# Attention with conditioned layer norms: how the row sums of the exponentials are split between POOL and PE in iterations 11 to 14

### What is the reference?

```python
h = _sln(hidden, w, ln_g, ln_b, Wg, bg, Wb, bb)            # conditioned layer norm
qkv = (h @ Wqkv.T + bqkv).reshape(B, N, num_heads, hd, 3)
energy = jnp.einsum('bhqd,bhkd->bhqk', q, k)
att = jax.nn.softmax(energy, axis=-1) / D ** 0.5           # needs the sum over k of exp(...)
out = jnp.einsum('bhqk,bhkd->bhqd', att, v)
out = out @ Wp.T + bp
h1 = out + hidden
return _sln(h1, w, ln_g, ln_b, Wg, bg, Wb, bb) + h1
```

### What was edited?

It acts in the 16 heads of iterations 11 to 14. In the first half of each head POOL makes the second addition too (slab 1 into slab 3, once DVE's addition and its own first are there), and PE sums slab 3 alone. In the second half POOL still makes one addition and PE sums the slabs 5 and 7. The counts of `pair_added` go from 2 to 3 a head, and the waits of PE and ACT follow: ACT may write slab 1 again once POOL's second addition has read it, where it waited for PE's sum.

```diff
@@ chain_sum (PE) @@
-                slabs = [SUM_SLOT[h]] if near else [SUM_SLOT[h] - 2, SUM_SLOT[h]]
+                slabs = [SUM_SLOT[h]] if near or h == 0 else [SUM_SLOT[h] - 2, SUM_SLOT[h]]
                 for n, slab in enumerate(slabs):
                     if near:
                         pe.wait_ge(pair_added, 16 * g + 4 * s + 2 * h + 2)
+                    elif h == 0:
+                        pe.wait_ge(pair_added, 12 * g + 3 * s + FIRST_BARE + 2)
                     elif n == 0:
-                        pe.wait_ge(slab_added, 8 * g + 2 * s + h + 1)
+                        pe.wait_ge(slab_added, 8 * g + 2 * s + 2)
                     else:
-                        pe.wait_ge(pair_added, 8 * g + 2 * s + 2 * FIRST_BARE + h + 1)
+                        pe.wait_ge(pair_added, 12 * g + 3 * s + FIRST_BARE + 3)
@@ exps (ACT) @@
                 if paired and not chained and k % 4 == 1:
-                    freed, count = sum_done, 2 * v + half + 1
+                    freed, count = (sum_done, 2 * v + 2) if half else (pair_added, 3 * v + FIRST_BARE + 2)
                 elif paired and not chained and k % 4 == 2:
-                    freed, count = pair_added, 2 * v + 2 * FIRST_BARE + half + 1
+                    freed, count = pair_added, 3 * v + FIRST_BARE + 1 + 2 * half
@@ pair_add (POOL) @@
-                if j % 2 and not near:
+                if j == 3 and not near:
                     return
                 if j % 2:
                     pool.wait_ge(slab_added, 8 * g + 2 * s + h + 1)
-                    pool.wait_ge(pair_added, total + j)
+                    pool.wait_ge(pair_added, total + j if near else 12 * g + 3 * s + FIRST_BARE + 1)
```

### What does the profiler show before the change?

How to read it: one execution, slowest core, us unless ns; L and a number is a source line. 1 busy time by engine, 2 the same in 40 slices (tenths; PEclk the granted TensorE clock), 3 DMA queues, 4 the chain that set the end, 5 groups by cost and what they waited for, 6 DMA issues and landing times.

```text
span 1367.0 us, 33449 instructions
## 1 busy us (share of the span) xinstructions
PE 1296.2 (95%) x10244; PEld 907.2 (66%) x10244; DVE 1054.9 (77%) x1754; ACT 701.5 (51%) x1374; POOL 1030.2 (75%) x641
## 2 busy tenths in 40 slices
PE   7898999999999999999999999999999999999993
PEld 4787776767676767677676767767655565655662
DVE  5334788888888888888787978888887989887635
ACT  4221355556565555555555555555555656555441
POOL 1554286777777699999999999998875757676945
PEclk9899899999999999999999999999999999999997
DMA  7467544444343554545543554535463434253321
GB/s 249 139 203 203 139 119 110 123 100 129 77 131 79 165 131 143 152 116 146 136 129 106 158 151 135 136 96 153 121 164 99 124 89 122 80 140 93 77 69 65
DMA packets 218183, 174.17 MB, mean 127 GB/s; under 512 B 105429, under 2 KB 186453, under 8 KB 218105
## 3 DMA queue, kind: packets, MB, share of 16 engines
q1 hardware_dynamic: 215032, 171.16, 45.8%
q10 hardware_dynamic: 3072, 2.04, 0.5%
HBM read 113.29 MB, written 58.51 MB: 126 GB/s over the span
## 4 chain that ended last, share of the span: by engine, by line
PE 55%; issue 15%; POOL 13%; DVE 8%; DMA 3%; POOLq 2%; ACT 2%; SPq 1%; DVEq 1%; ACTq 0%
PE ps_o L869 12%; PE ps_st L852 10%; POOL p L1693 8%; PE ps_a L838 8%; PE ps_w L743 7%; PE ps_w L801 5%; PE ps_s L889 4%; DVE half_max L1404 4%; PE ps_st L838 2%; PE ps_st L801 2%; DVE p L1331 1%; POOL h_tile L1559 1%; POOLq L1549 1%; PE ps_w L924 1%; DMA x_tile<-in_x 1%
## 5 line engine op out<-in xcount | busy, mean ns | idle before, releaser
L1165 ACT ACTIVATE p<-ps_st 128x512 f32<-128x512 f32 x864 | 485.9, 599 | 419.4 <-PE ps_st L852 391.5
L1693 POOL TENSOR_TENSOR p<-p 128x1024 f32<-128x1024 f32 x192 | 499.8, 2603 | 152.4 <-PE ps_o L869 143.9
L1404 DVE TENSOR_REDUCE half_max<-ps_a 128x1 f32<-128x512 f32 x729 | 483.2, 684 | 121.3 <-PE ps_a L838 117.3
L852 PE MATMUL ps_st<-q_stack,k_stack 98*128 98x512 f32 x1024 | 415.8, 408 | 6.8 <-ACT p L1165 1.7
L838 PE MATMUL ps_a<-k_stack,q_stack 96*128 96x512 f32 x729 | 306.8, 423 | 10.2 <-DVE half_max L1404 8.1
L852 PEld LDWEIGHTS ps_st<-q_stack,k_stack 98*128 98x128 f32 x1024 | 194.5, 190 | 72.0 <-ACT p L1165 41.1
L869 PE MATMUL ps_o<-p,v_head 128*32 128x256 f32 x3456 | 207.7, 380 | 0.0
L838 PEld LDWEIGHTS ps_a<-k_stack,q_stack 96*128 96x128 f32 x729 | 137.8, 190 | 85.5 <-issue 39.8
L1404 DVE TENSOR_REDUCE half_max<-ps_st 128x1 f32<-128x512 f32 x231 | 158.0, 684 | 25.0 <-PE ps_st L838 24.6
L801 PEld LDWEIGHTS ps_w<-hT_s,wqkv_s 128*128 128x128 f32 x1056 | 157.7, 190 | 20.4
L801 PE MATMUL ps_w<-hT_s,wqkv_s 128*128 128x256 f32 x1056 | 161.9, 281 | 0.0
(11 more groups left out here) (197 smaller groups left out, 1448.7 us busy)
## 6 DMA issues: line engine op xcount, KB each, us to landing
qk_scratch<-qkT_s SPq DMA_DIRECT2D x108, 256.0 KB, 2.4
q_stack<-qk_scratch SPq DMA_DIRECT2D x192, 128.0 KB, 2.6
k_stack<-qk_scratch SPq DMA_DIRECT2D x192, 128.0 KB, 2.9
x_tile<-in_x SPq DMA_DIRECT2D x34, 256.0 KB, 4.6
gq_s<-gain_bias_scratch SPq DMA_DIRECT2D x16, 512.0 KB, 4.3
v_scratch<-v_parts SPq DMA_DIRECT2D x32, 256.0 KB, 4.6
v_head<-v_scratch SPq DMA_DIRECT2D x64, 128.0 KB, 2.3
res_t<-in_x SPq DMA_DIRECT2D x24, 256.0 KB, 3.5
```

The lines of the kernel that those rows point to most:

```text
L852: pe.matmul(ps_st[:, (ST_BANK_WIDE if wide else ST_BANK)[2 * k + e], :], k_stack[0:98, s, k * 128:(k + 1) * 128], q_stack[0:98, s, e * 512 ...
L1165: nc.scalar.activation(p_of(step // 8, tiles)[:, k, e * 512:(e + 1) * 512], ps_st[:, (ST_BANK_WIDE if tiles else ST_BANK)[2 * k + e], :], ...
L1404: V.tensor_reduce(half_max[:, s % 2, item:item + 1], A_BANK[bank], AX.X, ALU.max).then_inc(a_used, 1)
L1693: G.tensor_tensor(p[:, 4 * h + 3, :], p[:, 4 * h + 2 - j % 2, :], p[:, 4 * h + 3, :], ALU.add).then_inc(pair_added, 1)
```

### How fast was the old version?

| | before |
|---|---|
| median of the runs, us | 1368.04 |
| profiled execution: its time, us | 1368.86 |
| profiled execution: span, us | 1367.0 |
| PE busy | 1296.2 us, 95% |
| DVE busy | 1054.9 us, 77% |
| POOL busy | 1030.2 us, 75% |
| ACT busy | 701.5 us, 51% |
| TensorE clock granted, mean | 0.982 |
| chain that ended last | PE 55%, issue 15%, POOL 13%, DVE 8% |

### What did the forecast say?

PE was taken to bound iterations 11 to 14. From 1368.0 us, 7.0 us off PE and about 0.5 us lost to DVE and shifted norms gave 1361.5 us, range 1357 to 1367.5.

### What happened to the run time?

Change in run time: -0.28%.

The changed kernel took 1362.78 us (median of 20 runs, 1361.59 to 1364.99); the kernel before took 1366.59 us in 20 runs. The ratio is 0.9972, with a 95% interval of 0.9966 to 0.9979. The kernel is faster by 3.8 us (2.9 to 4.6). One of the 20 runs of the kernel before, at 1773.35 us, was a slow one and stays out of the ratio; it was also one of the three runs behind the 1368.04 us that the forecast started from.

A forecast was written before the change was run, and what follows sets the result against it.

The forecast's parts named there:

- PE bounds these iterations, and a slab is worth 0.44 us, 7.0 us in all: Iterations 11 to 14: PE is the bound; one slab fewer in its sum at k = 0, 16 times 0.44 us, saves 7.0 us.
- About 0.5 us is lost to DVE and to shifted norms: Behind PE's sum: DVE's wait for PE, 0.90 us, exceeds the 0.44 saved; about 0.5 us of the gain goes.
- POOL has room for 48 us more: POOL's 16 more additions of some 3.0 us, 48 us, fit into its 48.7 + 31.7 us of waiting for PE's ps_o.
- So no new wait on the path: At PE's sum: POOL's second addition ends about 3.5 us ahead of it, and idle time takes up the moved norms.
- The strongest way to the other side: Where POOL has norms queued, its late second addition holds PE's sum 1 us in each of 16 heads: 1377 us.
- DVE takes the whole gain back: Milder rival: in the 16 heads DVE takes back all that PE saves, giving 1367 us; no separate chance given.

### Why was the prediction right on the side and the range, and too high on the gain?

The forecast was 1361.5 us (1357 to 1367.5), a gain of 6.5 us from a start of 1368.0. Measured were 1362.78 us and a gain of 3.8 us (2.9 to 4.6) against 1366.59 us for the kernel before. That 1362.78 lies so near 1361.5 is partly luck: from a start of 1366.6 the same sum gives 1360.1. **The main cause of the outcome is that PE, which bounds iterations 11 to 14, sums 16 slabs fewer: with that part alone the kernel took 4.2 us less (2.5 to 6.0). The main reason found for a gain of 3.8 and not 6.5 us is that in the first two heads of iteration 11 PE stands 0.38 + 1.67 = 2.05 us for POOL's second addition.** Another 0.7 us go in two heads in which POOL's moved norms stretch an addition of DVE's.

- *PE bounds these iterations, and a slab is worth 0.44 us, 7.0 us in all.* The size per slab was right: the sum of one slab takes 0.61 us where that of two took 1.05, and PE's busy time fell by 6.6 us. That shedding drives the gain was shown by doing it alone: with PE's part only and no second addition on POOL the kernel took 1362.91 us, and with 32 slabs shed 1360.06 us, 7.5 us less than before (5.7 to 9.3).
- *About 0.5 us is lost to DVE and to shifted norms.* This term was mis-sized. It rested on one head, in which DVE waited 0.90 us for PE, more than the 0.44 us saved; in just that head the change gained 0.08 us. DVE's addition of two slabs fell together with a multiplication of POOL's moved norm and took 2.12 instead of 1.22 us, and PE stood 0.68 us for the row maxima behind it. A second head, at 1174 us, did the same (gain 0.09 us), and together they lost 0.7 us. With PE's part alone, POOL's norms stood elsewhere: three other heads had the stretched addition (2.16 to 2.26 us), as in the kernel before, and gained at most 0.07 us, while those two gained 0.41 and 0.42. Where PE summed both slabs as before, a stretched addition cost nothing. No run took the stretching away by itself; it is shown by the same heads in different kernels.
- *POOL has room for 48 us more.* It was busy 47.9 us more, and its idle time ahead of its additions fell from 80.4 to 25.9 us. The room was there on average, and POOL's busy time was forecast rightly.
- *"So no new wait on the path."* This is the step that failed most. It was argued from one head, in which the second addition had about 3.5 us to spare, and in that head it held: the sum starts 1.75 us after `weighted`, as before. At the start of iteration 11 POOL is behind with output norms and with the second addition of the first head; in the second head its additions begin at 1008.65 instead of 1004.9 us, and PE waits 1.67 us. In the kernel before, the sum of the first head started 2.27 us behind POOL's addition, and one more takes 2.39: the forecast could have read this there. With the second addition left out in those two heads alone the wait was gone, and the trace gained 1.07 us more (1361.92 us, 4.8 us less than before). With POOL's norms ahead of them cut to 8 of 512 columns the wait was gone too (1363.57 us against 1367.83 for the kernel before beside it, 5.2 us less by the ratio, 3.3 to 7.2, so the trace shows it and not the time). POOL's part by itself, with nothing taken off PE, made the kernel slower by 1.8 us (0.4 to 3.0), and its trace lost 1.7 us in those two heads.
- *The strongest way to the other side: PE stands 1 us in each of 16 heads, 1377 us.* The mechanism was the right one, but it struck two heads of 16; at their sums the others lost at most 0.11 us each.
- *DVE takes the whole gain back, 1367 us.* It nearly did so in two heads of 16.

Between two fixed places of the program, around iterations 11 to 14, the trace gained 4.1 us. Of 7.0 us, PE's waits at the sums took 2.3 (2.05 in the first two heads, 0.25 in three others), the two heads with DVE's stretched addition 0.7, and two places in iteration 15 0.5, for which no cause was found; 0.74 us came on top because PE of the kernel before stood once for a transfer. That leaves 4.2. In time, PE's part alone, 4.2 us less, and POOL's part alone, 1.8 us more, make 2.4 us less, against 3.8 measured, which fits within their intervals.

What stays open: why timed runs of the two kernels that only relieve PE gain 4.2 and 7.5 us where their traces gain 6.4 and 11.3. A trace is one execution, and these were lucky ones: the two took 2.6 and 2.0 us less than the medians of their kernels, while the profiled execution of the kernel before took 2.3 us more than its median (1366.58 in 28 runs); of the 6.4 us, 0.5 came from its one wait for a transfer. Part of it can lie in the clock. Four of the eight profiled executions had one fall of TensorE's granted clock between 980 and 1300 us, to 0.66 to 0.80 in a slice of 5 us; where it fell in a stretch that was otherwise as before (at 988 us) it cost 1.7 us. The mean clock of the timed runs was 0.9804 with 32 slabs shed, against 0.9815 for the kernel before beside them, but 0.9818 against 0.9819 with 16 shed. Whether kernels with less work on PE meet such falls more often was not tested.

### What carries over to other kernels?

Work moved to an engine with idle time is free only where that idle time stands at the right moment: take the slack from the worst head, at the seams between stages, and not from one in mid-stage. It also moves what stands behind it on that engine: look where that now meets a third engine, here DVE, whose slack behind PE is no longer there once PE has less to do. When the work is to be moved anyway, leave the heads at the seam as they were; here no loss was measured, and the longest wait was gone. And before two profiled spans are subtracted, compare them at fixed places of the program: 3.1 of the 7.2 us between these two lay ahead of the change.

### What did the runs show of the hardware?

DVE's addition of two slabs in SBUF takes 1.22 us alone, 2.12 us where a multiplication of POOL's was already running (at 1111.19 us after the change) and 3.22 us where an addition of POOL's was (at 1011.39 us). The Trainium skill says, in "SBUF — State Buffer", section "Who interferes with whom", that DVE and GpSimd share one port pair, which is an exclusive lock, that a DVE instruction with two SBUF inputs contends with a GpSimd instruction that reads SBUF, and that the order of issue decides who blocks. The trace agrees: POOL's pair of additions ends at 1013.52 and DVE's addition, begun at 1011.39, ends 1.1 us later, at 1014.61. What it takes from the time hangs on DVE's slack behind it: with the extra additions made and PE summing both slabs without a wait for them, the 16 heads kept step with the kernel before to 0.2 us; where PE had shed a slab, a head with an addition of 2.1 us or more kept at most 0.09 of its 0.44 us.

The granted clock fell in three executions just behind a wait of PE's loads of 1.4 to 1.9 us for a transfer of row maxima, with 0.66 to 0.74 in the slice of 5 us, between the levels of 1.2 and 2.4 GHz. The Trainium skill, "TensorE: Matmul & The Clock Gate", section "What's actually happening", has the same two levels and ties the lower one to an idle TensorE. The traces agree as far as those three go, but such a wait alone does not settle it: the kernel before waited 1.2 us at such a place, and the kernel with POOL's addition but no wait of PE for it 1.5 us (at 1259 us), and the clock stayed at 1.00 both times; the fourth fall, to 0.80 at 988 us, came without such a wait.
